# The first parts of the gate/up weights: from ScalarE copies to casting DMAs on GpSimd's queue

### What is the reference?

```python
x = x + _layernorm(attn(_layernorm(x)))            # 2 heads, relu on q, k, v and the output
xf = _layernorm(x).reshape(-1, 256)
logits = xf @ router_w.T                           # 8 experts, the top 2 are taken
g = jnp.einsum('th,efh->etf', xf, gate_w)          # gate_w, up_w: (8, 688, 256) fp32
u = jnp.einsum('th,efh->etf', xf, up_w)
y = jnp.einsum('etf,ehf->eth', jax.nn.silu(g) * u, down_w)
out = jnp.einsum('te,eth->th', combine, y)
x = x + _layernorm(out)
```

### What was edited?

Part 0 of every chunk no longer comes from ScalarE. GpSimd issues eight pairs of casting DMAs, each pair for two chunks, straight from the weights in HBM into gu_wide and gu_narrow, with one semaphore for each pair. The staged copies of the weights are loaded as before, for the subtractions. The later steps of each chunk come one step earlier.

```diff
-        s_hi = sem("s_hi")
+        s_hi = [sem(f"s_hi{n}") for n in range(HI_PAIRS)]
...
@@ SyncE, round_
-                    c = weight_chunk(i, p, 2)
+                    c = weight_chunk(i, p, 1)
                     if c is not None and c + STAGES < WEIGHT_CHUNKS:
                         load_weights(c + STAGES)
...
@@ GpSimd
             pool.wait_ge(s_start, 3)
+
+            def cast_weights(n):
+                at = n * HI_CHUNKS
+                pool.dma_start(gu_wide[:, :, :].rearrange("p (c a) n -> p c a n", a=2)[:, at:at + HI_CHUNKS, 0, :],
+                               gate_up[at:at + HI_CHUNKS, :, 0:WIDE].rearrange("c p n -> p c n")).then_inc(s_hi[n], 16)
+                pool.dma_start(gu_narrow[:, :, :].rearrange("p (c a) n -> p c a n", a=PARTS)[:, at:at + HI_CHUNKS, 0, :],
+                               gate_up[at:at + HI_CHUNKS, :, WIDE:].rearrange("c p n -> p c n")).then_inc(s_hi[n], 16)
+
+            cast_weights(0)
...
             def round_(i, par, m, pair):
                 tiles = runs_tiles(m)
+                if i == 0:
+                    cast_weights(1)
...
                     root(1, i - 2)
                 if tiles and not (isinstance(m, int) and m == 0):
                     send_back(m - 1, 3)
+                if 1 <= i <= 3:
+                    cast_weights(2 * i + 1)
                 if has(i, 2):
                     root(2, i - 2)
...
                                    rows(x1)).then_inc(s_x1_saved, 16)
+                if i <= 2:
+                    cast_weights(2 * i + 2)
                 if has(i, 3) and not last_round(i):
                     dispatch(i - 3, 1 - par)
...
@@ ScalarE, round_
                 for p in range(12):
-                    c = weight_chunk(i, p, 0)
-                    if c is not None:
-                        act.wait_ge(s_stage_narrow[c % NARROW_STAGES], 16 * (c // NARROW_STAGES + 1))
-                        act.activation(gu_narrow[:, PARTS * c, :], stage_narrow[c % NARROW_STAGES], ACT.Copy
-                                       ).then_inc(s_hi, 1)
-                        act.wait_ge(s_stage_wide[c % STAGES], 16 * (c // STAGES + 1))
-                        act.activation(gu_wide[:, 2 * c, :], stage_wide[c % STAGES], ACT.Copy).then_inc(s_hi, 1)
                     if runs_tiles(m):
                         tile_third(m, p // 3, p % 3)
...
-                    c = weight_chunk(i, p, 1)
+                    c = weight_chunk(i, p, 0)
                     if c is not None:
                         act.wait_ge(s_left_ps, c + 1)
...
-                    if weight_chunk(i, p, 3) == WEIGHT_CHUNKS - 1:
+                    if weight_chunk(i, p, 2) == WEIGHT_CHUNKS - 1:
                         weight_last(WEIGHT_CHUNKS - 1)
...
@@ TensorE, weight_left and round_
-                pe.wait_ge(s_hi, 2 * c + 1)
+                pe.wait_ge(s_hi[c // HI_CHUNKS], 32)
...
-                    c = weight_chunk(i, p, 1)
+                    c = weight_chunk(i, p, 0)
...
-                    if weight_chunk(i, p, 3) == WEIGHT_CHUNKS - 1:
+                    if weight_chunk(i, p, 2) == WEIGHT_CHUNKS - 1:
                         weight_last(WEIGHT_CHUNKS - 1)
...
@@ VectorE, round_
-                    c = weight_chunk(i, p, 1)
+                    c = weight_chunk(i, p, 0)
                     if c is not None:
                         dve.wait_ge(s_stage_wide[c % STAGES], 16 * (c // STAGES + 1))
-                        dve.wait_ge(s_hi, 2 * c + 2)
+                        dve.wait_ge(s_hi[c // HI_CHUNKS], 32)
                         dve.tensor_tensor(gu_wide[:, 2 * c + 1, :], stage_wide[c % STAGES],
                                           gu_wide[:, 2 * c, :].bitcast(fp32), ALU.subtract).then_inc(s_lo, 1)
```

### What does the profiler show before the change?

How to read it: one execution, slowest core, us unless ns; L and a number is a source line. 1 busy time by engine, 2 the same in 40 slices (tenths; PEclk the granted TensorE clock), 3 DMA queues, 4 the chain that set the end, 5 groups by cost and what they waited for, 6 DMA issues and landing times. The chain is left out here.

```text
span 694.7 us, 14561 instructions
## 1 busy us (share of the span) xinstructions
PE 572.5 (82%) x3454; PEld 437.5 (63%) x3454; DVE 419.6 (60%) x1988; ACT 402.5 (58%) x1123; POOL 276.4 (40%) x338
## 2 busy tenths in 40 slices
PE   4766673899999999999999999999879999999200
PEld 2433332677778787777777777777657888887200
DVE  3899987778786776868677776845421222222170
ACT  5787763667575766756575666646434444444181
POOL 3012353154454535455353534445363332223271
PEclk9987975799999999999999999999999999999755
DMA  4554663466666666656666666656556767776595
GB/s 149 167 147 127 212 215 123 119 156 156 150 162 150 146 168 156 165 136 164 155 147 158 157 145 153 164 138 158 136 144 157 159 165 160 166 158 153 150 264 108
DMA packets 78143, 108.74 MB, mean 157 GB/s; under 512 B 9568, under 2 KB 43488, under 8 KB 78064
## 3 DMA queue, kind: packets, MB, share of 16 engines
q1 hardware_dynamic: 60000, 85.24, 41.9%
q0 software_dynamic: 18064, 22.56, 19.8%
HBM read 80.89 MB, written 26.88 MB: 155 GB/s over the span
## 5 line engine op out<-in xcount | busy, mean ns | idle before, releaser
L808 PE MATMUL bank<-arena 128*128 128x256 f32 (+1 forms) x852 | 224.6, 386 | 0.9 <-ACT arena L627 0.9
L787 PE MATMUL bank<-gu_wide,xT_buf 128*128 x568 | 176.8, 433 | 1.1 <-ACT xT_buf L622 0.6
L1313 DVE TENSOR_TENSOR arena<-arena,bank 128x256 f32<-128x256 f32 (+1 forms) x213 | 82.3, 387 | 144.2 <-ACT arena L616 143.0
L616 ACT ACTIVATE arena<-bank 128x256 f32<-128x256 f32 (+1 forms) x213 | 77.3, 363 | 155.9 <-PE bank L787 155.8
L808 PEld LDWEIGHTS bank<-arena 128*128 128x128 f32 (+1 forms) x852 | 146.0, 191 | 15.5 <-issue 2.1
L539 POOL DMA_INDIRECT expert_sum<-y_buf,meta x71 | 112.0, 1577 | 19.2 <-issue 10.6
L787 PEld LDWEIGHTS bank<-gu_wide,xT_buf 128*128 128x128 f32 x568 | 103.5, 192 | 18.3 <-issue 1.8
L480 POOL TENSOR_TENSOR ln_std<-ln_var,half 128x2 bf16<-128x2 bf16 x48 | 38.9, 810 | 168.1 <-DVE ln_var L1037 81.9
L627 ACT ACTIVATE arena<-bank 128x128 f32<-128x128 f32 (+1 forms) x426 | 94.1, 277 | 2.4 <-PE bank L796 2.4
L796 PE MATMUL bank<-identf,arena 128*128 128x128 f32 (+1 forms) x426 | 81.8, 274 | 14.1 <-DVE arena L1313 14.1
L516 POOL TENSOR_TENSOR pace<-half 128x1 bf16<-128x1 bf16 x87 | 18.5, 213 | 182.2 <-ACT y_buf L637 139.6
(11 more groups left out here) (193 smaller groups left out, 893.4 us busy)
## 6 DMA issues: line engine op xcount, KB each, us to landing
arena<-in_down_dram SPq DMA_DIRECT2D x213, 256.0 KB, 2.8
arena<-in_gate_up_dram SPq DMA_DIRECT2D x16, 512.0 KB, 3.6
tile_rows<-dispatched SPq DMA_DIRECT2D x71, 65.0 KB, 2.2
work<-in_base_dram SPq DMA_DIRECT2D x32, 128.0 KB, 2.6
out_dram<-work POOLq DMA_DIRECT2D x16, 256.0 KB
expert_sum<-y_buf SPq DMA_DIRECT2D x16, 256.0 KB, 3.5
gu_narrow<-expert_sum SPq DMA_DIRECT2D x8, 512.0 KB, 7.2
out_dram<-gu_narrow POOLq DMA_DIRECT2D x8, 512.0 KB, 7.6
```

The source lines that it names most:

```text
L616: act.activation(gated[k], ps_gu[k][:, 0:w], ACT.Silu).then_inc(s_gated, 1)
L787: last = pe.matmul(ps_gu[k][:, 0:w], x[:, n % 2, q // parts], weights.rearrange("p a n -> p (a n)"), start=(q == 0), stop=(q == CHUNKS * p ...
L808: last = pe.matmul(ps_out, hT[0:size, K % 2, q, :], down_w[0:size, K % DOWN_SLOTS, q * DIM:(q + 1) * DIM], start=(k == 0 and q == 0), stop ...
L1313: dve.tensor_tensor(gated[k], gated[k], ps_gu[k][:, w:2 * w], ALU.mult).then_inc(s_h, 1)
```

### How long did it take before?

| what | value |
|---|---|
| time, median of 3 runs | 697.82 us (697.26 to 697.98) |
| profiled execution: its time, and its span | 696.48 us, 694.7 us |
| busy PE (TensorE) | 572.5 us (82%) |
| busy DVE (VectorE) | 419.6 us (60%) |
| busy ACT (ScalarE) | 402.5 us (58%) |
| busy POOL (GpSimd) | 276.4 us (40%) |
| DMA | 108.74 MB, mean 157 GB/s |

### What was expected?

VectorE was taken to bound rounds 0 to 5 and TensorE the tiles behind. A gain of 2.5 us from the freed ScalarE and 2.5 us lost at the start cancel: 697.5 us, range 693.5 to 702.5 us.

### Did it help?

The kernel now needs 1.1% more time.

The kernel became slower: 704.92 us (median of 4 runs, 704.08 to 705.82) against 697.54 us (median of 4, 697.26 to 697.98), a ratio of 1.0106 with a 95% interval from 1.0088 to 1.0123. That is 7.4 us, and above the predicted range.

What follows compares the result with a forecast made beforehand.

Steps and rivals of the forecast that it cites:

- VectorE bounds rounds 0 to 5 and the tiles behind them are untouched: Between 18 and 110 us VectorE, busy 82.82 of 92 us, is the bound; TensorE bounds the tiles behind, which stay untouched.
- Sharing the DMA engines makes the second batch 1 to 4 us late: At the start, 4.2 MB of casts share the DMA engines with the second batch's load, making it 1 to 4 us later.
- Only the second batch and the first staged chunks were thought to be late: Loads named as late if casts fill the DMA engines at the start: second batch and first staged chunks, 5 us.
- After the start the casts have slack and cost nothing: After the start, the other five pairs, 7.0 MB, need 23 us of DMA engines that were 42% free for 92 us.
- GpSimd's 16 more issues fall where it is idle: In rounds 0 to 5, GpSimd issues 16 more DMAs, at times when it is idle; no cost in us given.
- A freed ScalarE is worth 2 to 3 us: In rounds 0 to 5, ScalarE loses 24.9 us of copies and answers sooner: 2 to 3 us gained, including VectorE's 1.3 us wait.
- The strongest way to the other side: Casts fill the DMA engines at the start, loads come 5 us late, full VectorE never wins that back: 702 us.
- The chance of 0.32 for slower: For the whole kernel, chances given were 0.38 faster, 0.30 within 0.2% and 0.32 slower.

### Why was the prediction wrong?

The main cause of the slowdown is that the casting DMAs of the first three pairs fill the DMA engines while the loads of the start are due, and VectorE, which bounds rounds 0 to 5, waits for those loads: the second batch is used 8.94 us later and the first expert tile comes 8.07 us later. With the casts' traffic added to the kernel before and nothing taken away, the kernel was 1.55% slower (1.21 to 1.88%), more than the 1.06% of the change. With only the last three of the eight pairs cast, one by one after 38 us, it was 0.46% faster (0.29 to 0.63%).

The prediction forecast 697.5 us, no change, from a gain of 2.5 us (ScalarE freed of its copies) and a cost of 2.5 us (a later start); the kernel took 704.92 us instead of 697.54.

- **VectorE bounds rounds 0 to 5 and the tiles behind them are untouched: right.** From the first tile on the kernel took 571.90 us before and 571.43 us after, and from 24 to 110 us VectorE was busy for 76.91 and 76.67 of 86 us.
- **Sharing the DMA engines makes the second batch 1 to 4 us late: the step that failed, a right mechanism with too small a size.** It was 8.94 us late (statistics at 23.19 instead of 14.25 us): its load was issued 2.51 us later and took 6.43 us longer. The prediction had itself worked out that the casts of the start, 4.2 MB, are some 14 us of all the engines, and then counted only a small part of them. But the loads of the start already filled the engines, with 1.4 MB of staged weights ahead of the second batch: in the kernel before they moved 317 to 426 GB/s from 9.6 to 13.2 us. From 12 to 24 us the engines now ran at a share of 1.09 and 364 GB/s instead of 0.50 and 163 GB/s. As the profile counts bytes (as written) the three pairs are 3.7 MB, an estimate of 10 us at 364 GB/s; 8.94 us of it became delay. The Trainium skill has this on its page "DMA: Bandwidth & Descriptors", section "Issuing engines are not separate DMA queues": DMAs started by the scalar, sync or gpsimd engine run on the same 16 DMA engines and interleave. The traces agree: a bias load of half a KB on SyncE's queue was waited for until 12.62 us behind GpSimd's casts, and it had been used at 8.04 us before.
- **Only the second batch and the first staged chunks were thought to be late: incomplete.** The biases were late too, so VectorE's first sum came at 16.25 us instead of 12.81. With two pairs deferred and the biases loaded first, TensorE waited 4.02 us for the last attention weights instead, and VectorE's first sum still came at 15.96 us.
- **After the start the casts have slack and cost nothing: not safe.** With the first three pairs copied by ScalarE again, the start was restored (second batch used at 14.32 us), and still the kernel was 0.58% slower (0.25 to 0.90%); two pairs issued between 17 and 20 us held back one staged chunk, and VectorE waited 3.32 us. In the changed kernel itself the later casts cost little: VectorE's longest wait for a load behind 24 us was 1.9 us. The mean free share of 42% over 92 us said nothing of the 12 us behind a burst.
- **GpSimd's 16 more issues fall where it is idle: right.** VectorE's waits for GpSimd up to the first tile were 2.6 us before and 2.4 us after.
- **A freed ScalarE is worth 2 to 3 us: a gain is there, its size is not isolated.** With three of the eight pairs cast, the kernel was 0.46% faster, already about 3 us. From the second batch to the first tile the kernel took 122.80 - 14.25 = 108.55 us before, 130.87 - 23.19 = 107.68 us after, and 135.77 - 24.31 = 111.46 us with the traffic but no relief. If traffic and relief simply add up, the later traffic costs 2.9 us and the relief gives 3.8 us back; that they do is not shown. With only the first three pairs cast, so no later traffic and less relief, the stretch took 131.18 - 24.39 = 106.79 us, shorter than in the changed kernel. The granted TensorE clock from 14 to 60 us differed too (0.89 before, 0.82 after, 0.70 with the traffic added). What is sure of the changed kernel is the net: 0.9 us of the late start were won back.
- **The strongest way to the other side was named, at 702 us.** It had the batch 5 us late and VectorE never winning it back. That mechanism is what happened, with 8.94 us at the second batch and 8.07 us at the first tile. The chance of 0.32 for slower and the upper bound of 702.5 us were too low for a mechanism whose price of 14 us of DMA time stood in the same text.

Open: whether bytes or the casting itself fill the engines, and why SyncE's issues took longer (2.51 of the 8.94 us). No plain, non-casting DMA of the same bytes was tried. The timed runs also don't share the loss out cleanly: casting the first three pairs alone gave 0.33 to 0.98%, the last five alone 0.25 to 0.90%. That the start is where the changed kernel loses rests on its trace.

### What carries over to other kernels?

Work moved from an engine to the DMA engines is free only where no load that is soon waited for stands behind it. Add the new bytes to the loads that are due in the same 10 or 20 us, and take what goes over the engines' rate as delay: here that estimate gives 10 us for a measured 8.94. A mean free share over a long stretch does not replace this sum. The loads that an engine waits for at the start were the worst place for a bulk transfer, though another queue issued it. Moving only the last three pairs, each alone and behind the start, left a gain (0.46% faster), where moving all of them lost 1.06%.

### What did the runs show of the hardware?

- Issues got slower too: SyncE's issue of the second wide staged load, 0.43 us in the kernel before, took 2.00 us beside GpSimd's casts in the changed one, and 1.83 us in the kernel with two pairs deferred, where only the first pair was under way. What in it takes longer is not shown.
- Tiny loads were held up as well: the second bias load, 0.5 KB, landed 8.7 us after its issue instead of 3.4 us, and the router weights, 8 KB, after 8.8 us instead of 4.8 us.
- The DMA engines gave 364 GB/s over 12 us when full (12 to 24 us of the changed kernel), above the prediction's estimate of 310 GB/s, made from a mean share of 0.58 at 180 GB/s.
- DMA engines that are full by their share cost nothing where VectorE waited for none of their loads: with the last three pairs alone cast, at a share of 0.99 and 262 GB/s from 36 to 48 us, VectorE was busy for 11.45 of 12 us, against 11.48 before.
